# Product operand kept as 32-bit words made by VectorE alone, and steps written into the first masks' places

**Trace summary.** One profiled execution on the slowest core, in us unless ns is written; L12 is line 12 of the kernel. 1 busy time (PEld: TensorE's weight loads), 2 busy tenths in 40 slices (PEclk: granted clock), 3 DMA queues, 4 the chain that ended last, 5 costly groups with the idle time before them and its releaser, 6 DMA issues.

```text
span 1111.0 us, 32613 instructions
## 1 busy us (share of the span) xinstructions
PE 1055.1 (95%) x13096; PEld 907.5 (82%) x13096; DVE 922.7 (83%) x1834; ACT 824.5 (74%) x691; POOL 1.6 (0%) x8
## 2 busy tenths in 40 slices
PE   5979999999999999999999998999999999999996
PEld 2439999999999999999654448999998999999442
DVE  3867999999999999999788137998997899978676
ACT  1159999999999999998154349878886888894551
POOL 0000000000000000000000000000000000000000
PEclk9989999999999999999999999999999999999999
DMA  8871111100011111110411012001000010000412
GB/s 339 338 302 40 40 40 40 40 30 29 29 37 37 40 40 40 40 41 2 134 58 76 38 41 77 21 21 40 21 21 22 26 35 21 20 21 30 123 68 84
DMA packets 21127, 70.63 MB, mean 64 GB/s; under 512 B 2848, under 2 KB 3744, under 8 KB 16384
## 3 DMA queue, kind: packets, MB, share of 16 engines
q1 hardware_dynamic: 20992, 68.66, 17.0%
HBM read 60.07 MB, written 8.59 MB: 62 GB/s over the span
## 4 chain that ended last, share of the span: by engine, by line
PE 69%; DVE 17%; issue 7%; ACT 4%; DMA 2%; DVEq 1%; SPq 0%; ACTq 0%; POOL 0%
PE psum L1049 41%; PE psum L1041 6%; PE psum L1012 6%; DVE arena L738 5%; PE psum L1118 4%; DVE num L760 4%; PE psum L1045 3%; ACT steps L451 3%; PE psum L1182 2%; PE psum L1159 2%; DVE step_v L710 2%; PE psum L1083 2%; DVE arena L750 1%; DMA arena<-adjT 1%; DMA feat<-xT 1%
## 5 line engine op out<-in xcount | busy, mean ns | idle before, releaser
L451 ACT ACTIVATE steps<-arena,thr_unit 128x1024 uint8<-128x1024 f32 (+1 forms) x464 | 668.4, 1517 | 11.0 <-DVE arena L738 9.4
L1049 PE MATMUL psum<-arena 128*128 128x100 bf16 (+1 forms) x9216 | 634.1, 225 | 23.4 <-DVE arena L738 12.1
L1049 PEld LDWEIGHTS psum<-arena 128*128 128x128 fp8e4 x9216 | 597.1, 97 | 29.3 <-issue 28.9
L738 DVE SCALAR_TENSOR_TENSOR arena<-steps,near 128x256 uint32<-128x256 uint32 (+1 forms) x464 | 247.7, 539 | 35.9 <-ACT steps L451 31.6
L1041 PE MATMUL psum<-arena 128*128 128x200 bf16 x1536 | 235.9, 249 | 7.2 <-DVE arena L702 7.2
L1045 PE MATMUL psum<-arena,near 128*128 128x100 bf16 x1536 | 223.5, 208 | 0.0
L750 DVE TENSOR_SCALAR arena<-arena 128x256 uint32<-128x256 uint32 (+1 forms) x416 | 142.4, 342 | 31.7 <-DVE arena L738 21.8
L1041 PEld LDWEIGHTS psum<-arena 128*128 128x128 fp8e4 x1536 | 150.0, 98 | 8.1 <-issue 8.0
L1045 PEld LDWEIGHTS psum<-arena,near 128*128 128x128 fp8e4 x1536 | 149.5, 97 | 0.0
L760 DVE TENSOR_REDUCE num<-psum 128x132 f32<-128x396 f32 (+1 forms) x256 | 126.7, 560 | 7.2 <-PE psum L1049 4.7
L1012 PE MATMUL psum<-w_proj,feat 128*128 128x512 f32 x256 | 114.8, 603 | 12.0 <-DMA feat<-xT 11.4
(11 more groups left out here) (76 smaller groups left out, 516.1 us busy)
## 6 DMA issues: line engine op xcount, KB each, us to landing
arena<-adjT SPq DMA_DIRECT2D x16, 1024.0 KB, 10.8
arena<-rows SPq DMA_DIRECT2D x16, 1024.0 KB, 5.0
arena<-rows SPq DMA_DIRECT2D x16, 512.0 KB, 3.8
feat<-xT SPq DMA_DIRECT2D x4, 1024.0 KB, 12.0
arena<-x SPq DMA_DIRECT2D x16, 256.0 KB, 2.7
x_keep<-arena SPq DMA_DIRECT2D x16, 256.0 KB, 2.0
arena<-x_keep SPq DMA_DIRECT2D x16, 256.0 KB, 2.7
out<-arena SPq DMA_DIRECT2D x16, 256.0 KB, 2.1
```

What stands on the lines that cost most here:

```text
L451: nc.scalar.activation(steps[:, lay.step_slot[use], 0:lay.W], row(lay, s % 2), ACT.Identity, bias=thr_unit[:, s % 2, 0, t:t + 1], scale=BIG)\
L738: nc.vector.scalar_tensor_tensor(out=masks(lay, slot, 0).bitcast(u32), in0=src.bitcast(u32), scalar=SIGNS, in1=near(lay, s, t).bitcast(u32 ...
L1049: last = nc.tensor.matmul(bank_out(lay, it, m, m + 1), masks(lay, t % MASK_SLOTS, m)[:, at], src[:, m, :], start=(first and m == 0), stop= ...
```

**Timings so far.**

| what | value |
|---|---|
| median of three runs | 1112.08 us |
| span of the profiled execution | 1111.0 us |
| TensorE busy | 1055.1 us (95%) |
| VectorE busy | 922.7 us (83%) |
| ScalarE busy | 824.5 us (74%) |
| ScalarE steps, L451 | 464 of 1517 ns mean, 668.4 us |
| ScalarE casts of the operand, L428 and L433 | 35 of 1015 ns and 35 of 1004 ns mean |
| VectorE subtractions, L698 and L702 | 35 of 1151 ns and 35 of 1154 ns mean |
| chain that ended last | PE 69%, DVE 17%, issue 7%, ACT 4% |

**Computes.**

```python
# layer 0 (16 heads, DH = 32); layer 1 is alike with 8 heads, DH = 64
seq = (x @ W_seq).reshape(N, H, DH)
scores = leaky_relu(score1[:, :, None] + score2[:, None, :], 0.2)
attn = softmax(scores where adj, axis=-1)
hidden = einsum('hij,jhd->ihd', attn, seq)
x = layernorm(x + elu(hidden @ W_out + b_out))
```

**Patch.** The operand is held as 32-bit words. VectorE writes the f32 product in the place of the high part; the bf16 that TensorE reads is the upper half of each word, so the cast is gone. VectorE subtracts this upper half from the word and writes the rest as the middle part, and likewise the low part. ScalarE no longer takes part. The steps go straight into the place of their first mask, which VectorE then makes in place; there are 16 such places, one for each tile. The second masks have their own places, four in the first layer and eight in the second. The step buffers and the f32 scratch tile `prod` are gone; some small tensors and the landing places of the adjacency move. In the first layer ScalarE's steps past the third tile of the first unit wait until the whole adjacency is converted.

```diff
-L0 = Layer("l0", 16, 2, (4, 9, 14), tuple(range(0, T, 3)))
-L1 = Layer("l1", 8, 4, (), ())
+L0 = Layer("l0", 16, 2, (4, 9, 14), tuple(range(0, T, 3)), 4)
+L1 = Layer("l1", 8, 4, (), (), 8)
...
         def pack(lay, slot):
-            o = PACK_AT[lay.name] // 2 + slot * T * lay.TILE
-            return flat.bitcast(bf16)[:, o:o + T * lay.TILE].rearrange("p (t m g) -> p t m g", t=T, m=2)
+            o = PACK_AT[lay.name] // 4 + slot * T * lay.TILE
+            return flat[:, o:o + T * lay.TILE].rearrange("p (t m g) -> p t m g", t=T, m=2)
...
+        def high_parts(lay, slot):
+            o = PACK_AT[lay.name] // 4 + slot * T * lay.TILE
+            return flat[:, o:o + T * lay.TILE].bitcast(bf16)[:, 1::2].rearrange("p (t m g) -> p t m g", t=T, m=2)
...
+        def slot_free(engine, gate, lay, q, s, t):
...
+            if t >= FREED:
+                engine.wait_ge(S[n, "acc_ready"], BANKS * lay.SB * q + BANKS * s)
+            else:
+                engine.wait_ge(S[n, "mask_slots_free"],
+                               FREED * lay.SB * q + (FREED * (s - 1) + max(BLOCK, t + 1) + FREED0))
+            engine.sem_inc(gate, 1)
...
@@ ScalarE, a step @@
-                    act.wait_ge(S[n, "first_made"],
-                                T * lay.SB * q + (last_tile + 1 + MASKS0))
-                    act.sem_inc(act_gate, 1)
-                    nc.scalar.activation(steps[:, lay.step_slot[use], 0:lay.W],
+                    slot_free(act, act_gate, lay, q, s, t)
+                    nc.scalar.activation(firsts(lay, t).bitcast(u8),
...
-                        if build and t == HIGH_AT:
...
-                            high(*args)
-                        if build and t == MIDDLE_AT:
-                            middle(*args)
...
@@ VectorE, the operand @@
                         nc.vector.tensor_tensor(
-                            src[:, :, :, 0:lay.DH],
+                            dst[:, :, :, 0, 0:lay.DH],
...
                     elif step == 1:
-                        dve.wait_ge(S[n, "hi_made"], made)
-                        nc.vector.tensor_tensor(src, src, dst[:, :, :, 0, :], ALU.subtract)\
-                            .then_inc(S[n, "r_made"], 1)
+                        dve.wait_ge(S[n, "x_made"], made)
+                        nc.vector.tensor_tensor(dst[:, :, :, 1, :], dst[:, :, :, 0, :], high[:, :, :, 0, :],
+                                                ALU.subtract).then_inc(S[n, "r_made"], 1)
                     else:
-                        dve.wait_ge(S[n, "mid_made"], made)
-                        nc.vector.tensor_tensor(dst[:, :, :, 2, :], src, dst[:, :, :, 1, :],
+                        dve.wait_ge(S[n, "r_made"], made)
+                        nc.vector.tensor_tensor(dst[:, :, :, 2, :], dst[:, :, :, 1, :], high[:, :, :, 1, :],
                                                 ALU.subtract).then_inc(S[n, "lo_made"], 1)
...
@@ VectorE, the masks @@
+                    tile = firsts(lay, t).bitcast(u32)
                     nc.vector.scalar_tensor_tensor(
-                        out=masks(lay, slot, 0).bitcast(u32), in0=src.bitcast(u32), scalar=SIGNS,
-                        in1=near(lay, s, t).bitcast(u32), op0=ALU.bitwise_xor, op1=ALU.bitwise_and)\
-                        .then_inc(S[n, "first_made"], 1)
+                        out=tile, in0=tile, scalar=SIGNS, in1=near(lay, s, t).bitcast(u32),
+                        op0=ALU.bitwise_xor, op1=ALU.bitwise_and).then_inc(S[n, "first_made"], 1)
...
+                    back = split.index(t) - lay.SECOND
+                    if back >= 0:
+                        slot_free(dve, dve_gate, lay, q, s + 1, split[back])
+                    else:
+                        slot_free(dve, dve_gate, lay, q, s, split[back + len(split)])
                     dve.wait_ge(S[n, "first_made"], T * SB * q + (T * s + t + 1 + MASKS0))
...
@@ TensorE @@
-                    src = pack(lay, lay.pack_slot(s))[:, t]
+                    src = high_parts(lay, lay.pack_slot(s))[:, t]
```

More of the change, by code:

```diff
@@ L29 @@
 UNITS = 16
-MASK_SLOTS = 8
-STEP_SLOTS = 6
+FREED0 = 8
 AHEAD = 3
 NORM_AT = (5, 7, 8, 10)
-THR_AT, HIGH_AT, MIDDLE_AT, BUILD_AT = 13, 10, 13, (4, 11, 14)
+THR_AT, BUILD_AT = 3, (4, 11, 14)
 X1_LAG = 7
@@ L52, with __init__ @@
 GROUPS2 = (0, 4, 8, 12, 14, 16)
[L55 to L62, removed]
 class Layer:
-    def __init__(self, name, heads, body_units, vector_tiles, whole_tiles):
+    def __init__(self, name, heads, body_units, vector_tiles, whole_tiles, second_slots):
         self.name = name
@@ L85, in __init__ @@
         self.split_tiles = [t for t in range(T) if t not in whole_tiles]
-        self.step_slot, self.step_last = slot_rounds(len(self.scalar_tiles) * body_units, STEP_SLOTS)
+        self.SECOND = second_slots
     def head(self, q, s):
@@ L142, in gat_kernel @@
         wa = sb("wa", [P, 2, KT, 32], f32)
[L143 to L148, removed]
         bmax_part = sb("bmax_part", [P, 16], f32)
@@ L154, in gat_kernel @@
         thr_unit = sb("thr_unit", [P, 2, 2, T], f32)
-        prod = sb("prod", [P, 1056], f32)
-        step_v = sb("step_v", [P, N], u8)
+        b_out_sb = thr[:, 0:D]
         num = sb("num", [P, 1056], f32)
+        ab = num[:, 0:T * 32]
+        tmp = num[:, T * 32:T * 48]
+        tmp2 = num[:, T * 48:T * 64]
         den = sb("den", [P, 528], f32)
@@ L163, in gat_kernel @@
         rstd = sb("rstd", [P, T], f32)
[L168 to L174, removed]
+        SECOND_AT = {lay.name: T * lay.W for lay in LAYERS}
+        ROW_AT = {lay.name: (T + lay.SECOND) * lay.W for lay in LAYERS}
+        PACK_AT = {lay.name: ROW_AT[lay.name] + 2 * 4 * lay.W for lay in LAYERS}
+        ROW0, PACK0 = ROW_AT["l0"], PACK_AT["l0"]
+        ARENA = max(PACK_AT[lay.name] + 2 * 4 * T * lay.TILE for lay in LAYERS)
         arena = sb("arena", [P, ARENA // 4], f32)
         flat = arena[:, :]
-        adj_in = flat[:, 0:ADJ_SLOTS * N].rearrange("p (s n) -> p s n", s=ADJ_SLOTS)
         wprod = flat[:, ROW0 // 4:ROW0 // 4 + N]
@@ L180, in gat_kernel @@
         resid = flat[:, 0:T * D].rearrange("p (t d) -> p t d", t=T)
-        scT = flat[:, 13312:13312 + 512]
+        scT = flat[:, PACK0 // 4:PACK0 // 4 + 512]
         TMP = T * D
@@ L210, in gat_kernel @@
                          "bmax_made", "exps_ready", "exps_made", "a_rows_out",
-                         "v_ready", "v_copied", "x_made", "hi_made", "r_made", "mid_made", "lo_made",
+                         "v_ready", "v_copied", "x_made", "r_made", "lo_made",
                          "row_loaded0", "row_loaded1", "thr_made", "step_made",
@@ L258, in abv, with adj_slot, firsts, seconds @@
             return ab[:, 0:T * 2 * lay.H].rearrange("p (t c) -> p t c", t=T)
-        def prodv(lay):
-            return prod[:, 0:lay.PT * 2 * lay.C].rearrange("p (t m c) -> p t m c", t=lay.PT, m=2)
+        def adj_slot(s):
+            o = (1 + s) * N if s < 3 else PACK0 // 4 + T * L0.TILE
+            return flat[:, o:o + N]
         def width(tiles):
             return tiles.stop - tiles.start
-        def masks(lay, slot, m):
-            o = (slot * 2 + m) * lay.W
+        def firsts(lay, t):
+            return flat.bitcast(f8)[:, t * lay.W:(t + 1) * lay.W]
+        def seconds(lay, s, t):
+            use = len(lay.split_tiles) * s + lay.split_tiles.index(t)
+            o = SECOND_AT[lay.name] + use % lay.SECOND * lay.W
             return flat.bitcast(f8)[:, o:o + lay.W]
@@ L274, in pack, with high_of @@
         def pack(lay, slot):
-            o = PACK_AT[lay.name] // 2 + slot * T * lay.TILE
-            return flat.bitcast(bf16)[:, o:o + T * lay.TILE].rearrange("p (t m g) -> p t m g", t=T, m=2)
+            o = PACK_AT[lay.name] // 4 + slot * T * lay.TILE
+            return flat[:, o:o + T * lay.TILE].rearrange("p (t m g) -> p t m g", t=T, m=2)
         def parts(lay, slot):
             return pack(lay, slot)[:, :, :, 0:PARTS * lay.C].rearrange("p t m (r c) -> p t m r c", r=PARTS)
+        def high_parts(lay, slot):
+            o = PACK_AT[lay.name] // 4 + slot * T * lay.TILE
+            return flat[:, o:o + T * lay.TILE].bitcast(bf16)[:, 1::2].rearrange("p (t m g) -> p t m g", t=T, m=2)
+        def high_of(lay, slot):
+            return high_parts(lay, slot)[:, :, :, 0:PARTS * lay.C]\
+                .rearrange("p t m (r c) -> p t m r c", r=PARTS)
         def bank_out(lay, it, m0, m1):
@@ L295, in gat_kernel @@
         FREED = T - BLOCK
+        def slot_free(engine, gate, lay, q, s, t):
+            n = lay.name
+            if isinstance(q, int) and q == 0 and s == 0:
+                return
+            if t >= FREED:
[4 more added lines that the diff above has]
+            engine.sem_inc(gate, 1)
         block = ctx.enter_context(nc.Block())
@@ L335, in _ @@
                     sp.wait_ge(adj_made, t - ADJ_SLOTS + 1)
-                sp.dma_start(adj_in[:, t % ADJ_SLOTS, :], adjT[t * P:(t + 1) * P, :])\
```

(75 more changed lines are left out.)

24 lines of the change are left out of this document (4 added, 20 removed).

**After the run.** Faster: a run takes 1.2% less time than it did.

The changed kernel takes 1099.59 us (median, 1097.83 to 1100.44) against 1112.43 us for the kernel before in the same session; the ratio is 0.988 with a 95% interval of 0.9868 to 0.9892. It is faster by 12.8 us. The forecast was 1095 us, within 1086 to 1107.

A forecast was written before the change was run, and what follows sets the result against it. The prediction took hand-offs among three nearly level engines to bound the first layer, with ScalarE's late steps starting the chain. Savings of 13 us in its units, 3 and 1 at the starts, 17 from 1112, gave 1095 us, range 1086 to 1107.

The forecast's parts named there:

- the first start: First layer's start: of TensorE's 7.2 us wait for the first product operand, about 3 us go without hand-offs to ScalarE.
- The chain in the first layer: First layer's units: ScalarE's late last steps delay VectorE's eight drains, so the next unit's fourth tile reaches TensorE late.
- The step that failed: First layer's units: without both casts, about 2 us a unit, ScalarE needs some 25 us and leaves the chain.
- The size of the gain in a unit: First layer: a unit of about 28.2 us becomes 27.2, saving about 1.0 us; 15 us over its units, 13 taken.
- The floor forecast: First layer's unit: VectorE's 26.9 us plus 0.3 for waits after first masks, 27.2, just above TensorE's 27.0.
- The discount of 2 us: First layer: 13 of 15 us taken, since second masks wait on four places and bring more semaphore work.
- The subtractions did cost what they had: VectorE keeps all its operations, and its subtractions should cost what they did before.
- The second layer's start: TensorE waits 3.8 us for the second layer's first product operand; about 1 us goes without hand-offs to ScalarE.
- In the second layer's units nothing changes.: Second layer's units: TensorE hardly waits there, so no gain or loss was counted.
- its way to a slower kernel: TensorE reads every second 16-bit word a tenth slower in both layers' units: about 78 us more, 1190 us; slower overall 0.09.

**Why the prediction was right, and where it was not.**

The time fell within the range (1099.6 us, forecast 1095 with 1086 to 1107), but the reason given for most of it was only half of the cause. That the sum landed so near is in part luck. Against the 17 us forecast, the first layer's units gave 3.1 us more and fewer disturbances in the second layer's units 3.4 us that the sum did not have; its slower matmuls took 8.3 us, and the first start gave 0.7 us of the 3 after what its first unit lost again.

**The chain in the first layer.** The prediction said that ScalarE's last steps of a unit come late, so that VectorE's eight drains and the next masks come late. The chain of engines was right; the place was not. VectorE had caught up by the end of a unit and waited for ScalarE's steps 1 and 2 of the next one, after which it drains. **The step that failed** is "the change takes both casts, about 2 us a unit, from ScalarE, which then ... falls off the chain". With the casts left out of the old kernel and all else as it was, the first-layer unit stayed at 28.47 us and the kernel took 1111.0 us against 1114.25: ScalarE then simply idled 3.7 us a unit, waiting for thresholds that VectorE copied at tile 13. The change also copies them at tile 3 (`THR_AT`), which the prediction did not weigh; in the changed kernel ScalarE then does need some 25 us a unit (25.58 us in 28) and is off the chain.

**The main cause of the measured outcome.** Fourteen units of the first layer became 16.1 us shorter together, of which slower matmuls in the second layer took 8.3 us back. In the first layer two limits lay on top of each other within about 0.1 us: ScalarE could not begin a unit before the thresholds were copied at tile 13, and could not pass its second cast before VectorE's subtraction at tile 11. Taken away from the old kernel one at a time, they gave 3.3 us (the casts) and 0.8 us (the thresholds, within the noise); together they gave 18.5 us (1096.35 against 1114.81) and a unit of 27.39 us, where either alone left it at 28.45 to 28.47. The changed kernel removes both. With the thresholds alone put back to tile 13 it took 1114.85 us, all its gain gone, with a unit of 28.43 us.

**The casts' own time.** The prediction counted the 2 us of ScalarE's work. Two operations of that size put back into the changed kernel without any wait left the units at 27.38 us, with ScalarE busy 27.86 of 28 us. With the casts' waits for VectorE as well the unit was 28.88 us and the kernel took 1121.24 us. So the work alone was not the limit; work and wait together were. The prediction left the wait out, 1.7 us a unit in the trace before (125 to 535 us):

```profile
ACT arena L433 <- DVE prod L698: 23.4, 14, 1.7
```

With it ScalarE's time adds up to the unit: in the 28.45 us from one second cast to the next (240.61 to 269.06) it waits 1.63 us for the subtraction and is at work for all the rest but 0.1 us. No run has the wait without the work.

**The size of the gain in a unit.** The prediction took a unit of 28.2 us from the 509 matmuls in a stretch of 28 us; by the start times it was 28.47, since the matmuls do not lie evenly in a unit. The floor forecast was VectorE's, 27.2 us, just above TensorE's 27.0. Measured: the first units take 27.19 us, which is TensorE's pace, while VectorE uses up its lead; from the seventh on they take 27.38 us, with VectorE busy 27.56 of 28 us. Over the first layer's second to fifteenth units this is 16.1 us (398.5 against 382.4), against 13 forecast. The discount of 2 us for the four second places and for more semaphore work was not needed. The subtractions did cost what they had: 1251 ns each, against 1251 and 1254 before. That VectorE became the limit was right: when a packed operand made TensorE faster, the unit stayed at 27.37 us.

**The starts.** Of the 7.2 us that TensorE waited for the first layer's first operand, 3 were to go. The wait was 6.1 us in this trace, and 6.2 to 7.2 us in the traces of the four variants of the changed kernel, so this term was sized too high. (The two old kernels without the casts waited 4.2 us, but TensorE had stopped about 4 us later there, and they started at 82.2 us.) The first unit started 2.0 us earlier, part of it because TensorE had stopped 0.8 us earlier; but the old kernel with nothing but the thresholds moved started at 82.60 us against 81.16, so starts differ by over 1 us from trace to trace. The first unit then lost 1.3 us. Its first 96 matmuls took 7.37 us instead of 6.37, more of them at the low granted clock (0.50, 1.2 GHz of 2.4), which lasted until about 84 us in both traces after TensorE had been idle for 6 and 7 us. That the earlier start caused this is not shown: with the thresholds put back to tile 13 the changed kernel started at 80.08 us and took 6.78 us for them, and the old kernel with both limits removed started at 82.19 us and took 7.40. The second layer's start gained 1.2 us, against 1 forecast; the wait there went from 3.8 to 2.5 us.

**"In the second layer's units nothing changes."** Wrong, and the largest miss in size. Reading every second 16-bit word makes a matmul of 196 columns start 87.1 ns after the one before instead of 85.0, a unit 22.29 us instead of 21.77, 8.3 us over 16 units. With the operand packed again in the changed kernel (and its low part left out) the spacing was 85.0 ns and the kernel took 1092.69 us, 0.9801 of before instead of 0.988. The prediction had this mechanism as its way to a slower kernel, at a tenth of TensorE's time, but left it out of the sum; it is 2.4% there. Matmuls of 100 columns, each with its own load of weights, stay 45 ns apart in both kernels. In the first layer a split tile (two matmuls of 100 columns for each block of 128 rows) takes 1.44 us in both kernels, a whole tile (200 and 100 columns) 2.13 us instead of 2.08.

The Trainium skill, page "SBUF — State Buffer", section "Specifications (TRN2)", says that SBUF has lines of 16 bytes, that two hits on a line suffice for full bandwidth, and that each move to a new line pays. By the part on two hits, columns four bytes apart, four to a line, should be free. The trace does not agree in full: they cost 2.1 ns in 85.0 for a matmul of 196 columns.

**What made up for some of it.** The second layer's units were disturbed less: its first took 1.64 us more than an undisturbed one before and nothing after, and the eighth and ninth 2.7 us more before and 0.9 us after. That is 3.4 us, which was not in the sum. The first unit's part goes with the thresholds and casts: the old kernel with both removed also had 21.78 us there, with either alone 23.4 us or more. For the eighth and ninth no run isolates the cause, which stays open.

In sum, from the two traces: start 2.0, first unit -1.3, fourteen units 16.1, last unit -0.3, second start 1.2, slower matmuls -8.3, fewer disturbances 3.4: 12.8 us, with roundings the 13.0 us by which the spans differ.

**What to carry to other kernels.**

When an engine is almost fully busy, ask what its first operation of a round waits for, not only how much work it has. Count a wait in the midst of its work together with the work: here the work alone fitted into a unit of 27.4 us, work and wait together did not. Two limits may hide each other within 0.1 us: removing one shows next to nothing, and the trace of that experiment names the second. A constant that says when a small helper operation is done (here a copy of 0.17 us) can decide whether a rewrite gains anything. The old kernel with packed operand, the copy early and the casts out (its high part left out with them) reached 1096.35 us without any of the new places. Changing the memory step of an operand that TensorE streams has to be priced on the stage where the stream bounds it, by the spacing of its matmuls.

**What the runs showed of the hardware.**

- A bf16 operand streamed with a step of four bytes adds 2.1 ns to a matmul of 196 columns (85.0 to 87.1 ns at a granted clock of 1.00), and about 3 ns to a pair of 200 and 100 columns (130 to 133 ns); matmuls of 100 columns stay at 45 ns each. Whether the cost goes by columns or by instructions no run tells.
- The spacing is very regular: fourteen of the first fifteen second-layer units of the changed kernel are 22.29 us long to 0.01 us, so within this stage a difference of 0.1% can be read from one trace where the total time can't show it. The start of the stage is not as regular: the first layer's first unit started at 81.16 and at 82.60 us in two kernels that differ in nothing before it.
- After 6 to 7 us of idle time TensorE's granted clock was 0.50 and stayed there until about 84 us, both when TensorE restarted at 81.16 us and at 79.17 us. In the seven other traces it rose between 83.9 and 87.4 us: the two that restarted at 82.19 and 82.21 us had it back at 87.4 and 86.4 us. So what an earlier restart buys can't be read from one pair of traces.
- VectorE's subtractions of 128x1056 took 1251 ns with f32 words in place and a bf16 operand at a step of four bytes, against 1251 and 1254 ns before: there the step cost nothing.
